# Fewer semaphore clears between stages, and routing tables ahead of the shared products in two drains

### What is the reference?

```python
x = x + _L0_xattn_ref(_layernorm(x), ctx, ctx, ...)   # 8 heads of 32
x = x + _L0_ffn_ref(_layernorm(x), ...)               # 16 experts, top 2, and a shared expert of 352
x = x + _L1_xattn_ref(_layernorm(x), ctx, mask)       # masked attention, no weights
x = x + _L1_ffn_ref(_layernorm(x), ...)               # 32 experts, top 6, and a shared expert of 192

# a mixture, for each token
probs = softmax(x @ gate); topw, topi = top_k(probs, K)     # layer 1: sigmoids, weights made to sum to 1
y = sum over the chosen e of  w[e] * expert_e(x)
z = shared_expert(x)                                        # silu(x W1) * (x W3) @ W2
return y + z
```

### What was edited?

Four of the five clears with their barriers go; the one after the experts of layer 0 stays, and there the semaphores of three stages are cleared together. In the attention with heads, the rank matmuls of the last tile come ahead of a shared product, the count comes right behind that product, and the table is made ahead of the last slot, with DVE's shared addition moved behind the slots in the drain. In the masked attention the rank comes ahead of both shared products of a drain slot, the count at the end of slot 17, DVE's table steps ahead of slot 18, and the copies of the table ahead of slot 19.

```diff
         setup(nc, m, a)
-        m.phase.end()
         with nc.sbuf_tensor("bias_in", [P, 16 * 352], F32) as m.bias_in:
             attend_heads(nc, m, a)
-            m.phase.end()
             experts(nc, m, LAYERS[0])
-            m.phase.end()
+        m.phase.clear()
         attend_masked(nc, m, a)
-        m.phase.end()
         experts(nc, m, LAYERS[1])
-        m.phase.end()
         finish(nc, m, out)
...
+def router_pe_count(nc, pe, m, r):
     pe.wait_ge(r.s_cum, NT + 1)
     pe.wait_ge(r.s_key, NT)
     nc.tensor.matmul(r.count_ps, m.ones[:, :], r.cum[:, :], start=True, stop=True).then_inc(r.s_counts, 1)
...
 # attention with heads, TensorE
                 def turn_weights(t):
                     pe.wait_ge(r.s_weights, t + 1)
                     pe.wait_ge(r.s_key, t + 1)
+                    if t == NT - 1:
+                        pe.wait_ge(r.s_tab, 1)
...
+                    if routed and not now:
+                        router_pe_rank(nc, pe, m, r, i - 3)
                     if added:
                         shared_out(i - 4)
+                    if i == NT + 2:
+                        router_pe_count(nc, pe, m, r)
                     if now:
                         scores(i)
-                    if routed:
+                    if routed and now:
                         router_pe_rank(nc, pe, m, r, i - 3)
+                    if routed:
                         shared_in(i - 3)
                         turn_weights(i - 3)
...
-                each_slot(step, 0, 4)
+                each_slot(step, 0, 3)
+                pe.wait_ge(s_cwT, NT)
                 router_pe_tables(nc, pe, m, r)
+                step(NT + 3)
 # attention with heads, VectorE
-                    if added:
+                    if added and now:
                         shared_add(t4)
...
                     if routed:
                         router_dve_slots(nc, dve, r, t3)
+                    if added and not now:
+                        shared_add(t4)
...
-                each_slot(step, 1, 4)
+                each_slot(step, 1, 3)
                 router_dve_tables(nc, dve, m, r)
+                router_dve_keep_tables(nc, dve, m, r)
+                step(NT + 3)
 # masked attention, TensorE
+                    if routed and not now:
+                        router_pe_rank(nc, pe, m, r, i - 2)
                     if added:
                         shared_out(i - 4)
                     if shared:
                         shared_in(i - 3)
-                    if routed:
+                    if routed and now:
                         router_pe_rank(nc, pe, m, r, i - 2)
+                    if i == NT + 1:
+                        router_pe_count(nc, pe, m, r)
...
-                each_slot(step, 0, 4)
+                each_slot(step, 0, 3)
                 router_pe_tables(nc, pe, m, r)
+                step(NT + 3)
 # masked attention, VectorE
-                each_slot(step, 1, 4)
+                each_slot(step, 1, 2)
                 router_dve_tables(nc, dve, m, r)
+                step(NT + 2)
+                router_dve_keep_tables(nc, dve, m, r)
+                step(NT + 3)
```

More of the change, by code:

```diff
@@ L125, in take, with clear @@
         return self.taken[-1]
-    def end(self):
+    def clear(self):
         self.nc.clear_and_free_semaphores(self.taken)
@@ L520, in router_pool_wait_all @@
         pool.wait_ge(r.s_sent[i], 16 * r.l.top * NT // ROWS)
-def router_pe_tables(nc, pe, m, r):
+def router_pe_count(nc, pe, m, r):
     pe.wait_ge(r.s_cum, NT + 1)
@@ L527, in router_pe_tables @@
     nc.tensor.matmul(r.count_ps, m.ones[:, :], r.cum[:, :], start=True, stop=True).then_inc(r.s_counts, 1)
+def router_pe_tables(nc, pe, m, r):
     pe.wait_ge(r.s_tab, TABLE_STEPS)
@@ L531, in router_pe_tables, with router_dve_keep_tables @@
     last.then_inc(r.s_rows_ps, 1)
+def router_dve_keep_tables(nc, dve, m, r):
+    v, l = nc.vector, r.l
+    e = l.experts
+    dve.wait_ge(r.s_rows_ps, 1)
+    parts = slice(TAB_PAD + l.full, TAB_PAD + l.full + e)
+    v.tensor_copy(m.tab[:, 0, TAB_PAD:TAB_PAD + l.full], r.table_ps[:, 0:l.full])
+    v.tensor_copy(m.tab[:, 1, TAB_PAD:TAB_PAD + l.full], r.table_ps[:, P:P + l.full])
+    v.tensor_copy(m.tab[:, 0, parts], m.iota_e[l.n][0:1, :])
+    v.scalar_tensor_tensor(m.tab[:, 1, parts], r.tf[0:1, :], float(P), m.list0[l.n][0:1, :], ALU.mult, ALU.add).then_inc(r.s_tables, 1)
+    dve.wait_ge(r.s_tables, 1)
 def router_dve_tables(nc, dve, m, r):
@@ L561, in router_dve_tables @@
     then(v.tensor_scalar(r.col[:, 1:2], r.col[:, 1:2], float(l.zero_row), None, ALU.min))
[L562 to L569, removed]
 def tile_of(u, j, by, unroll=2):
@@ L726, in step @@
                         attend(i - 1)
+                    if routed and not now:
+                        router_pe_rank(nc, pe, m, r, i - 3)
                     if added:
                         shared_out(i - 4)
+                    if i == NT + 2:
+                        router_pe_count(nc, pe, m, r)
                     if now:
                         scores(i)
+                    if routed and now:
+                        router_pe_rank(nc, pe, m, r, i - 3)
                     if routed:
-                        router_pe_rank(nc, pe, m, r, i - 3)
                         shared_in(i - 3)
```

### What did one profiled run look like?

The page is one execution under the profiler, slowest core; times in us unless marked ns, Lnnn a source line. Parts: engine busy times, 40 slices in busy tenths (PEclk is TensorE's granted clock), DMA queues, the critical chain, the costliest instruction groups (busy, mean ns, idle before and its releaser), DMA issues. The chain is left out here.

```text
span 788.1 us, 16311 instructions
## 1 busy us (share of the span) xinstructions
PE 602.5 (76%) x3754; PEld 507.5 (64%) x3755; DVE 440.4 (56%) x1625; ACT 305.7 (39%) x932; POOL 348.0 (44%) x395
## 2 busy tenths in 40 slices
PE   1799999975599898917877877548779999999300
PEld 1588888874377676715766766436668888988300
DVE  3477777753144443436777666315445665666288
ACT  2677777732244343414343332023223334434100
POOL 4133344331043332421777777505446666665400
PEclk9999999997699999965788888559989999999855
DMA  5634443400465321025767763237666666343197
GB/s 143 192 113 117 120 124 113 188 31 30 104 189 140 93 70 26 29 77 150 248 228 222 237 241 117 101 93 216 207 184 176 180 193 184 91 114 98 54 414 315
DMA packets 104741, 117.44 MB, mean 149 GB/s; under 512 B 41501, under 2 KB 90460, under 8 KB 104546
## 3 DMA queue, kind: packets, MB, share of 16 engines
q1 hardware_dynamic: 87490, 76.95, 34.5%
q0 software_dynamic: 14592, 37.30, 13.2%
q10 hardware_dynamic: 2592, 2.41, 0.9%
HBM read 69.29 MB, written 53.58 MB: 156 GB/s over the span
## 5 line engine op out<-in xcount | busy, mean ns | idle before, releaser
L1216 POOL DMA_INDIRECT results<-moe_y,moe_place_and_weight x176 | 172.7, 981 | 214.7 <-ACT moe_y L1146 105.4
L1089 PE MATMUL bank<-w_in,moe_rowsT 128*128 x704 | 175.2, 372 | 0.0
L513 POOL DMA_INDIRECT lists<-route_rows,route_slots x128 | 126.1, 985 | 89.9 <-DVE route_slots L495 58.8
L1089 PEld LDWEIGHTS bank<-w_in,moe_rowsT 128*128 128x128 f32 x704 | 130.5, 196 | 20.9 <-issue 1.4
L1103 PE MATMUL banks<-w_out,moe_hiddenT 96*128 (+1 forms) x448 | 129.7, 389 | 6.0 <-DVE moe_hiddenT L1179 6.0
L1082 PE MATMUL bank<-ident,moe_rows 128*128 128x128 f32 x352 | 71.6, 286 | 37.1 <-DMA moe_rows<-lists 30.1
L1129 ACT ACTIVATE moe_rowsT<-bank 128x256 f32<-128x256 f32 x176 | 66.8, 379 | 59.5 <-PE bank L1082 59.0
L1082 PEld LDWEIGHTS bank<-ident,moe_rows 128*128 128x128 f32 x352 | 48.2, 145 | 61.4 <-DMA moe_rows<-lists 35.3
L1103 PEld LDWEIGHTS banks<-w_out,moe_hiddenT 96*128 96x128 f32 (+1 forms) x448 | 72.0, 192 | 12.4 <-issue 8.7
L1174 DVE TENSOR_TENSOR moe_hidden<-bank,moe_silu 128x96 f32<-128x96 f32 x128 | 33.0, 257 | 74.5 <-ACT moe_silu L1139 68.5
L1139 ACT ACTIVATE moe_silu<-bank 128x96 f32<-128x96 f32 x128 | 32.1, 251 | 108.2 <-PE bank L1089 108.2
(11 more groups left out here) (174 smaller groups left out, 1018.7 us busy)
## 6 DMA issues: line engine op xcount, KB each, us to landing
moe_rows<-lists SPq DMA_DIRECT2D x176, 128.0 KB
finish_results<-results SPq DMA_DIRECT2D x16, 768.0 KB
w_in<-in_wgu SPq DMA_DIRECT2D x16, 384.0 KB, 4.2
w_in<-in_w SPq DMA_DIRECT2D x16, 352.0 KB
lists<-zrow SPq DMA_DIRECT2D x32, 160.0 KB
masked_results<-results SPq DMA_DIRECT2D x16, 256.0 KB, 4.5
w_out<-in_wd SPq DMA_DIRECT2D x16, 192.0 KB, 4.9
w_out<-in_w SPq DMA_DIRECT2D x16, 176.0 KB
```

Source lines behind the costliest of these rows:

```text
L513: pool.indirect_dma_start(m.lists[r.l.n][:, :], bass.IndirectOffsetOnAxis(ap=r.slot[:, t % 2, k:k + 1], axis=0), r.pay[:, t % ROWS, :], No ...
L1089: last = mm(gu_ps[k % 2][:, 0:2 * f], xT[:, k % 2, c, :], m.w_in[:, c, bass.ds(e * (2 * f), 2 * f)], start=(c == 0), stop=(c == DC - 1))
L1216: pool.indirect_dma_start(m.res[l.n][:, :], bass.IndirectOffsetOnAxis(ap=at[:, k, 0:1].bitcast(U32), axis=0), y[:, k, :], None, bounds_che ...
```

### How fast was the old version?

| what | us |
| --- | --- |
| time, median of 3 (792.5 to 795.69) | 794.72 |
| the profiled execution: its own time | 789.81 |
| the profiled execution: span of the trace | 788.1 |
| end of DVE's table in the attention with heads, to the first load of the experts | 198.83 to 203.55: 4.72 |
| end of DVE's table in the masked attention, to the first load of the experts | 512.95 to 520.67: 7.72 |

### What happened to the run time?

New time over old: 1.0095, so slower.

The changed kernel takes 798.83 us (median of 8 runs, 796.74 to 801.6), the kernel before 791.69 us beside it (8 runs, 787.01 to 795.69): a ratio of 1.0095, 95% interval 1.0057 to 1.0132. It is slower by 7.1 us at the medians. The profiled execution of after took 801.51 us (span 799.7), that of before 789.81 us, so this pair stands 11.7 us apart, more than the medians: that of before is among the faster of its runs, that of after among the slowest of its own.

What follows compares the result with a forecast made beforehand. Borders were taken as bound by the last engine's exit, then clear, barrier and first load, so savings pass on nearly one for one. 2.6 + 3.0 + 7.0 = 12.6 us won gave 782 us, 8 in 10 within 776 to 789.

Steps and rivals of the forecast that it cites:

- The step that failed: Drain of the attention with heads: rank ahead of a shared product starts it and all behind it about 1.3 us later.
- The masked drain: Masked attention's drain: table ended at 512.95, shared addition at 508.75; about 1.2 us given back, 3.0 us won.
- The clears: Stage borders: each clear with its barrier estimated at 1.75 us; taking out four wins 7.0 us.
- The table made early, in the shadow of the shared products: Drain of the attention with heads: stage ends with the shared addition at some 196.2, not the table at 198.83; 2.6 us won.
- The slower way that the prediction named: Borders hide the clears, later shared products run at a lower clock and end behind the old table: about 799 us; 0.03.

### Why was the prediction wrong?

The prediction was 782 us, from a gain of 12.6 us: 7.0 from taking out four clears of semaphores with their barriers, 2.6 from the drain (the last slots) of the attention with heads, 3.0 from the drain of the masked attention. The kernel lost 7.1 us at the medians.

The step that failed, and the main cause of the outcome: the prediction said that putting the rank matmuls, which count how many tokens chose each expert, ahead of a shared expert's product in the drain of the attention with heads delays that product and all behind it by 1.3 us in all. It counted one such place, the last tile's, and no change of TensorE's clock. The edit moves the rank of the last three tiles, and in the profiled pair the last shared addition starts at 207.99 us instead of 194.52, ten times the delay that was counted. The rank needs the choice, which VectorE has just made, so TensorE idles 1.2 to 1.9 us in each of three slots where it would have run a shared product. TensorE's granted clock then falls at about 164 us instead of 181, and the shared inputs run nearer 1.2 than 2.4 GHz: 5.46 us instead of 2.90. The rank put ahead alone, in the kernel before, makes it 1.0103 (1.0068 to 1.0138) times as long, 800.6 against 792.2 us: 8.4 us at the medians. Eight matmuls that do nothing, placed where TensorE waited, with the order left as changed, bring the full clock back to 180 us, every shared input to 2.90 us, and the kernel from 798.8 to 790.7 us. So it is the clock that turns a wait of under 2 us into the loss. The clock records of the seven traces say the same: the first fall in the drain comes at 163.6 and 165.5 us with the rank ahead, each time inside the first added wait, at 182.8 with the waits filled, and at 172.4 to 181.0 in the four with the rank in its old place. These four also show that the old order falls early in some executions; why it does was not isolated, and the kernel before was profiled in one of its late falls. The Trainium skill, "TensorE: Matmul & The Clock Gate", Part 1, says that the array's clock is set by how busy TensorE has been recently. The traces agree: the clock fell first, at 163.6 and 165.5 us, where waits were added, and held to 182.8 us where they were filled.

The masked drain: the prediction read VectorE's table, which ends at 512.95 us, as the end of the stage, since no scatter (GpSimd's transfer of rows to the experts' lists) was still landing behind it. No packet moved then, which is right, but the next stage did not wait for VectorE. In the trace's semaphore events of the kernel before, VectorE enters the exit barrier at 513.23 us and the last engine, GpSimd, at 516.53. Between its last scatter's landing and that entry the trace's instruction records have one long instruction of GpSimd, a DRAIN of 7.89 us, which the timeline leaves out. In all seven traces this entry comes 8.22 to 8.23 us behind the landing of the last scatter, 7.88 to 7.89 us of it the DRAIN, wherever VectorE ends. With the table made early and the rank in its old place, VectorE's end came 5.0 us earlier in the stage than in the kernel with the clears alone taken out, and the stage was 0.03 us shorter. So the 3.0 us were not there to be won.

And the same reordering made the masked drain longer. With the rank ahead of the shared products, those wait for the choice too, 2.52 and 1.29 us; the tanh of the shared expert comes later, and behind it on ScalarE and VectorE the weights and slots of the next tile; the last scatter ends 162.0 us into the stage instead of 158.5. With the heads' rank put back already, putting the masked rank back too brought the masked stage from 175.5 to 172.2 us, and the kernel from 1.0017 to 0.9951 of the kernel before. Here the path is one of waits, and the clock changes little: the 16 matmuls of a slot's shared input take 2.75 to 3.62 us there, and took 3.09 to 3.62 before.

The clears: right in direction, mis-sized by two. A clear with its barrier was put at 1.75 us. In the semaphore events of the kernel before, at the end of the attention with heads, the exit barrier is released at 199.32 us and the barrier behind the clear at 200.17: 0.85 us. The prediction had taken this from the 5.1 us ahead of finish, with 2 us for the landing and over half of the rest for the clear; in the trace the landing has 1.34 us of it, a DRAIN of GpSimd there too 2.51, and the clear 0.79. The ways from one stage to the next show the same: the first load after setup came 0.74 us sooner, the one into finish 0.80, and from VectorE's end in the attention with heads it took 3.67 us instead of 4.72. Four such gains are 3.4 us, less about 0.2 us where the one clear that is left, now of three stages, takes 1.31 us instead of 1.10. Alone, the clears brought 0.9952 (0.9928 to 0.9975), 2.9 us at the medians.

The table made early, in the shadow of the shared products, in the attention with heads: the mechanism came true, for the last shared addition is now the stage's end. Without the rank's new place it brought VectorE's end to 191.0 us into the stage, where it was 191.8 before, but with clocks that fell at different times these 0.7 us of single executions show little; over both drains the early tables brought nothing that can be measured (0.9951 with them, 0.9952 without).

The slower way that the prediction named, 799 us, came close in time, which is in part luck, and half of it in mechanism: the shared products did run at a lower clock and end behind the old table. But it took the clears for hidden, which they were not, and any loss of over 0.5% was given 3 in 100, though the busy times already showed the clock at 0.66 from 180 us on in the same drain.

One difference stays open. In the experts of layer 0, whose code the change doesn't touch, the profiled executions of all five kernels without the clears took 148.1 to 148.9 us and the two with them 144.6 to 144.7. In all five the clock records have a stretch of 6.83 us at half the clock from 56.5 to 57.6 us into that stage, and in the other two the clock is full there. In the changed kernel this gives 0.83 from 269 to 289 us, behind a wait of TensorE of 3.05 us, and in the kernel before 1.00 from 260 to 280, behind the same wait of 2.95 us. Whether this comes of the clears or of where the clock happened to be wasn't isolated; as the clears alone make the kernel faster, it does not carry the loss.

### What carries over to other kernels?

In a drain, where TensorE has little work left, an operation that waits for another engine should not be put ahead of one that is ready: count not only the wait, but what the later products cost at half the clock. Before the end of a stage is shortened, find which engine enters its barrier last. The engine whose last instruction in the timeline ends latest need not be it: here the way from VectorE's end to the next stage differed between three kernels without a clear there (6.67, 11.67 and 12.61 us), while that from GpSimd's last scatter stayed at 13.06 to 13.07 us. A clear of semaphores with its barrier is worth about 0.8 us here (0.74 to 1.05 us where one was taken out): take it out, but expect no more.

### What did the hardware show that was not expected?

Filler work can pay: eight matmuls of 2.0 us in two slots and 3.6 us in a third, longer than the waits they stood in, shortened the stage by 10.6 us. GpSimd left the masked stage 8.22 us after its last scatter had landed, with no packet moving; 7.9 us of that is one DRAIN instruction, which stands in the trace's instruction records and not in the timeline. In all seven traces GpSimd's DRAIN at a stage's end took 2.7 us behind the 32 scatters of the attention with heads, 4.0 behind the 48 of the experts of layer 0 and 7.9 behind the 96 of the masked attention, but 2.5 behind the 128 of the experts of layer 1; what sets its length was not found.
